# A four-layer image network on one core: an image pair split image by image, the steps of a split reordered, and sums, epsilon and warmers of later stages changed

**Trace summary.** One profiled execution on the slowest core, in us unless ns is written; L12 is line 12 of the kernel. 1 busy time (PEld: TensorE's weight loads), 2 busy tenths in 40 slices (PEclk: granted clock), 3 DMA queues, 4 the chain that ended last, 5 costly groups with the idle time before them and its releaser, 6 DMA issues.

```text
span 316.6 us, 5497 instructions
## 1 busy us (share of the span) xinstructions
PE 282.6 (89%) x2033; PEld 179.8 (57%) x2033; DVE 223.2 (71%) x397; ACT 171.6 (54%) x329; POOL 117.5 (37%) x107
## 2 busy tenths in 40 slices
PE   8997697949789987999999998999799999998996
PEld 8685333313233332433333456786799999756876
DVE  3969796838869996899998434347999145365795
ACT  7553886827588886788884130373183030484401
POOL 5000658636876779689875100013050000000000
PEclk9999887989979997999999999999989997999999
DMA  6633405190004500160000647930000000000001
GB/s 204 169 41 50 79 12 206 21 132 0 3 0 75 79 0 0 34 119 0 3 0 2 219 161 135 136 38 2 2 0 2 0 2 0 3 0 3 0 0 33
DMA packets 42332, 15.54 MB, mean 49 GB/s; under 512 B 39289, under 2 KB 40578, under 8 KB 42050
## 3 DMA queue, kind: packets, MB, share of 16 engines
q1 hardware_dynamic: 42306, 15.20, 23.1%
HBM read 8.24 MB, written 2.49 MB: 34 GB/s over the span
## 4 chain that ended last, share of the span: by engine, by line
PE 53%; DVE 24%; ACT 7%; POOL 6%; issue 6%; DMA 2%; SPq 1%; ACTq 0%; DVEq 0%
PE PS L1347 10%; PE PS L1565 8%; PE PS L1253 6%; DVE prod L774 6%; PE PS L1363 5%; POOL prod L547 4%; PE PS L1411 3%; ACT hat_x L1096 2%; DVE mhat L765 2%; ACT upper L1084 2%; PE PS L1694 2%; DMA rows<-parts 2%; PE PS L1333 2%; PE PS L1425 1%; PE PS L1334 1%
## 5 line engine op out<-in xcount | busy, mean ns | idle before, releaser
L774 DVE TENSOR_TENSOR prod<-PS,hat_x 128x1024 f32<-128x1024 f32 x72 | 87.4, 1215 | 7.4 <-PE PS L1347 6.8
L547 POOL TENSOR_TENSOR prod<-prod 128x512 f32<-128x512 f32 x62 | 78.7, 1273 | 34.7 <-DVE prod L774 34.5
L1347 PE MATMUL PS<-mhat,img 64*128 64x512 f32 (+1 forms) x320 | 84.3, 610 | 4.4 <-DVE prod L774 3.9
L1090 ACT ACTIVATE abs_x<-PS 128x512 f32<-128x512 f32 x72 | 42.9, 596 | 24.7 <-PE PS L1334 22.3
L1253 PE MATMUL PS<-idle 128*128 128x128 f32 x344 | 47.8, 296 | 1.0 <-POOL idle L526 1.0
L1253 PEld LDWEIGHTS PS<-idle 128*128 128x128 f32 x344 | 45.2, 210 | 3.8 <-issue 2.8
L765 DVE SCALAR_TENSOR_TENSOR mhat<-PS,upper 128x256 f32<-128x256 f32 x72 | 30.2, 419 | 17.2 <-ACT upper L1084 16.6
L1347 PEld LDWEIGHTS PS<-mhat,img 64*128 64x128 f32 x320 | 28.7, 197 | 23.6 <-issue 15.7
L1096 ACT ACTIVATE hat_x<-abs_x 128x1024 f32<-128x1024 f32 x36 | 38.2, 1061 | 0.0
L1333 PEld LDWEIGHTS PS<-rows,above 48*128 48x128 bf16 x72 | 6.9, 96 | 51.4 <-issue 46.2
L1333 PE MATMUL PS<-rows,above 48*128 48x256 bf16 x72 | 20.1, 280 | 15.0 <-ACT abs_x L1090 9.3
(11 more groups left out here) (298 smaller groups left out, 442.0 us busy)
## 6 DMA issues: line engine op xcount, KB each, us to landing
taps<-taps_dram SPq DMA_DIRECT2D x16, 120.0 KB, 4.2
cblock<-cblock_dram SPq DMA_DIRECT2D x1, 1585.5 KB, 6.5
mix<-mix_dram SPq DMA_DIRECT2D x1, 1462.0 KB, 7.0
taps_dram<-taps_half SPq DMA_DIRECT2D x4, 256.0 KB, 3.6
taps_dram<-taps_half SPq DMA_DIRECT2D x4, 224.0 KB, 2.4
deform<-deform_dram SPq DMA_DIRECT2D x1, 788.5 KB, 7.1
matrices<-m_plus_dram SPq DMA_DIRECT2D x4, 128.0 KB, 3.4
matrices<-m_minus_dram SPq DMA_DIRECT2D x4, 128.0 KB, 3.5
```

The costliest lines, as they stand in the source:

```text
L547: nc.gpsimd.tensor_tensor(prod[:, q % NPROD, k, :, 0], prod[:, q % NPROD, k, :, 0], prod[:, q % NPROD, k, :, 1], ALU.add).then_inc(both_re ...
L774: V.tensor_tensor(prod[:, q % NPROD, k].rearrange("p h s t -> p h (s t)"), PS[:, S1 + 2 * k:S1 + 2 * k + 2, :], hat_x[:, q % NBUF], ALU.mu ...
L1090: A.activation(abs_x[:, h], PS[:, X_REP, :], ACT.Abs).then_inc(abs_x_ready, 1)
L1347: last = M.matmul(PS[:, S1 + 2 * k + h, c0:c1], img[half, b, k, :], mhat[half, q % NBUF, c0:c1], start=True, stop=True)
```

**Timings so far.**

| what | us |
|---|---|
| time, median of 3 runs (lowest to highest) | 317.3 (314.68 to 317.88) |
| the profiled execution: its own time / span of the trace | 318.39 / 316.6 |
| busy: TensorE / VectorE / ScalarE / GpSimd | 282.6 / 223.2 / 171.6 / 117.5 |
| VectorE's 72 products (line 774): busy, mean of one, idle before them | 87.4, 1.215, 7.4 |
| VectorE's 72 tents (line 765): busy, mean of one, idle before them | 30.2, 0.419, 17.2, of which 16.6 ended by ScalarE's `upper` |
| GpSimd's 62 sums of pairs (line 547): busy, mean of one, idle before them | 78.7, 1.273, 34.7 |
| GpSimd's seven operations of one whole split | 0.79, 0.79, 0.78, 1.27, 0.74, 1.27, 0.75 |
| VectorE's idle time before the tent at 88.36 us (second split in the loop) | 2.68 |
| the scaling by 1/6 (line 860) at 201.01 us, the matmul that it releases (line 1458) | 0.43, starts at 201.58 |
| the transpose of the first half's sums (line 1518) at 217.97 us | 0.65 |

**Reference program.**

```python
x = x + deformable_conv(group_norm(x))   # layer 0
x = conv_block(x)                        # layer 1, ends in a hard swish
t = tokens(x)
t = t + linear_attention(ln(t))          # layer 2
t = t + spectral_ffn(ln(t))
t = t + softmax_attention(ln(t))         # layer 3
t = t + mixture_of_experts(ln(t))

# layer 0, for 8 groups g and 9 points p of each token:
mask = softmax(logits over the 9 points)
out  = sum_p mask * bilinear_sample(img_g, y_p, x_p)
# end of layer 1
hard_swish(z) = z * clip(z + 3, 0, 6) * (1/6)
# layer 2
ln(v) = (v - mean(v)) / sqrt(var(v) + 1e-5)
num/den = (q . cumsum(k v)) / (q . cumsum(k) + 1e-6)
```

**Change tried.**

- Loop: the second image pair becomes two units of one image each, begun at pairs 0 and 4. In every split GpSimd makes masks and masked rows one after the other behind the sums of the pair after the split's begin (before: two pairs after it, with a sum between them). Columns (`x`) are cast and subtracted ahead of rows (`my`), and the last of the lowest parts comes four pairs after the begin (before: five).
- End of layer 1 to layer 2: the hard swish's factor 1/6 is no longer applied by VectorE; the norm takes 36 times the epsilon, and the transposed tokens are scaled where ScalarE copies them.
- Linear attention: all sums are copied by ScalarE; before, the second half's denominators were copied by VectorE, ahead of its work on the first half.
- Warmers: 9 to 7 behind layer 1, 22 to 16 and 20 in the two transposes to channels.

The core of the diff (left out: declarations of tiles and semaphores):

```diff
-        UNITS = [(0, slice(0, TH)), (0, slice(TH, NB))] + [(bq, slice(0, NB)) for bq in range(1, BQ)]
+        UNITS = [(bq, ns) for bq in range(2) for ns in (slice(0, TH), slice(TH, NB))] + [(bq, slice(0, NB)) for bq in (2, 3)]
+        UNIT_OF = (0, 1, 2, 3, 4, 4, 5, 5)
...
-        SPLIT_AT = {0: 2, 8: 3, 17: 4}
+        SPLIT_AT = {0: 2, 4: 3, 8: 4, 17: 5}
...
                 else:
-                    sp.wait_ge(low_parts, 1 + b // B2)
+                    sp.wait_ge(low_parts, UNIT_OF[b])
                 if b >= RING:
...
             nc.gpsimd.memset(eps[:, 1:2], 1e-5).then_inc(eps_set, 1)
+            nc.gpsimd.memset(eps[:, 2:3], 36e-5).then_inc(eps_set, 1)
             nc.gpsimd.memset(picks[:], 0.0).then_inc(picks_zero, 1)
...
+            def x_left(u):
+                pool.wait_ge(high_parts, 2 * u - 1)
+                nc.gpsimd.tensor_tensor(x_of(rest[:, UNITS[u][1]]), x_of(points_of(u)), part_of(u, 0)[1],
+                                        ALU.subtract).then_inc(rest_ready, 1)
+
             def my_left(u):
-                pool.wait_ge(high_parts, 2 * u - 1)
+                pool.wait_ge(high_parts, 2 * u)
                 nc.gpsimd.tensor_tensor(my_of(rest[:, UNITS[u][1]]), my_of(points_of(u)), part_of(u, 0)[0],
...
-            def x_left(u):
-                pool.wait_ge(high_parts, 2 * u)
-                nc.gpsimd.tensor_tensor(x_of(rest[:, UNITS[u][1]]), x_of(points_of(u)), part_of(u, 0)[1],
-                                        ALU.subtract).then_inc(rest_ready, 1)
+            def x_lowest(u):
+                pool.wait_ge(mid_parts, 2 * u - 1)
+                nc.gpsimd.tensor_tensor(part_of(u, 2)[1], x_of(rest[:, UNITS[u][1]]), part_of(u, 1)[1],
+                                        ALU.subtract).then_inc(x_low, 1)
             def my_lowest(u):
-                pool.wait_ge(mid_parts, 2 * u - 1)
+                pool.wait_ge(mid_parts, 2 * u)
                 nc.gpsimd.tensor_tensor(part_of(u, 2)[0], my_of(rest[:, UNITS[u][1]]), part_of(u, 1)[0],
-                                        ALU.subtract).then_inc(my_low, 1)
-
-            def x_lowest(u):
-                pool.wait_ge(mid_parts, 2 * u)
-                nc.gpsimd.tensor_tensor(part_of(u, 2)[1], x_of(rest[:, UNITS[u][1]]), part_of(u, 1)[1],
                                         ALU.subtract).then_inc(low_parts, 1)
+            x_left(1)
             my_left(1)
-            x_left(1)
+            x_lowest(1)
             my_lowest(1)
-            x_lowest(1)
             for q in range(NCH):
...
                     from_best(SPLIT_AT[q])
-                if begun(q, 2):
-                    masks(SPLIT_AT[q - 2])
-                if begun(q, 3):
-                    my_left(SPLIT_AT[q - 3])
-                if begun(q, 5):
-                    x_lowest(SPLIT_AT[q - 5])
-                add_points(q, 1)
-                if begun(q, 2):
-                    masked_rows(SPLIT_AT[q - 2])
-                if begun(q, 3):
-                    x_left(SPLIT_AT[q - 3])
                 if begun(q, 4):
                     my_lowest(SPLIT_AT[q - 4])
+                add_points(q, 1)
+                if begun(q, 1):
+                    masks(SPLIT_AT[q - 1])
+                    masked_rows(SPLIT_AT[q - 1])
+                if begun(q, 2):
+                    x_left(SPLIT_AT[q - 2])
+                    my_left(SPLIT_AT[q - 2])
+                if begun(q, 3):
+                    x_lowest(SPLIT_AT[q - 3])
                 if q in PARITY_AT:
...
             V.scalar_tensor_tensor(cat[:], lin[:], 0.1, lin[:], ALU.mult, ALU.max).then_inc(conv_ready, 1)
-            step(hard_swish6(6, hid[:]))
-            V.tensor_scalar(tA[:], hid[:], 1.0 / 6.0, None, ALU.mult).then_inc(conv_ready, 1)
+            hard_swish6(6, hid[:]).then_inc(conv_ready, 1)
...
-            dve.wait_ge(pv2_ps, B // 2)
-            V.tensor_copy(sums[:, 1, T:N], PS[:, DEN2_BANK[1], 0:T]).then_inc(den_read, 1)
             dve.wait_ge(tT_ready, 1)
...
-            def cast_high(u, i):
+            def x_high(u):
+                act.wait_ge(mxy_ready, 2 if u == 1 else len(MXY))
+                A.activation(part_of(u, 0)[1], x_of(points_of(u)), ACT.Copy).then_inc(high_parts, 1)
+
+            def my_high(u):
                 act.wait_ge(points_ready, u)
-                A.activation(part_of(u, 0)[i], (my_of, x_of)[i](points_of(u)), ACT.Copy).then_inc(high_parts, 1)
-
-            def cast_mid(u, i):
-                act.wait_ge(rest_ready, 2 * u - 1 + i)
-                A.activation(part_of(u, 1)[i], (my_of, x_of)[i](rest[:, UNITS[u][1]]), ACT.Copy).then_inc(mid_parts, 1)
+                A.activation(part_of(u, 0)[0], my_of(points_of(u)), ACT.Copy).then_inc(high_parts, 1)
+
+            def x_mid(u):
+                act.wait_ge(rest_ready, 2 * u - 1)
+                A.activation(part_of(u, 1)[1], x_of(rest[:, UNITS[u][1]]), ACT.Copy).then_inc(mid_parts, 1)
+
+            def my_mid(u):
+                act.wait_ge(rest_ready, 2 * u)
+                A.activation(part_of(u, 1)[0], my_of(rest[:, UNITS[u][1]]), ACT.Copy).then_inc(mid_parts, 1)
...
             read_upper(0, 0)
-            cast_high(1, 0)
-            cast_high(1, 1)
+            x_high(1)
+            my_high(1)
             read_x(0, 1)
...
             column_hats(0)
-            cast_mid(1, 0)
-            cast_mid(1, 1)
+            x_mid(1)
+            my_mid(1)
             for slot in range(2):
...
                     exponent(SPLIT_AT[q - 1])
-                if begun(q, 3):
-                    cast_high(SPLIT_AT[q - 3], 1)
+                if begun(q, 2):
+                    x_high(SPLIT_AT[q - 2])
                 if begun(q, 4):
-                    cast_mid(SPLIT_AT[q - 4], 0)
+                    my_mid(SPLIT_AT[q - 4])
                 if q + AHEAD < NCH:
...
                 if begun(q, 2):
-                    cast_high(SPLIT_AT[q - 2], 0)
-                if begun(q, 4):
-                    cast_mid(SPLIT_AT[q - 4], 1)
+                    my_high(SPLIT_AT[q - 2])
+                if begun(q, 3):
+                    x_mid(SPLIT_AT[q - 3])
                 if q == NCH - 2:
...
             act.wait_ge(var2_ps, 1)
-            A.activation(tok_v[:], PS[:, 4, 0:NB * BQ], ACT.Sqrt, bias=eps[:, 1:2]).then_inc(std2_ready, 1)
+            act.wait_ge(eps_set, 3)
+            A.activation(tok_v[:], PS[:, 4, 0:NB * BQ], ACT.Sqrt, bias=eps[:, 2:3]).then_inc(std2_ready, 1)
             act.wait_ge(tT_ps, 1)
-            A.activation(tT[:], PS[:, 5, :], ACT.Copy).then_inc(tT_ready, 1)
+            A.activation(tT[:], PS[:, 5, :], ACT.Copy, scale=1.0 / 6.0).then_inc(tT_ready, 1)
             A.activation(unread[:], bn_std[:], ACT.Exp)
...
                 act.wait_ge(pv2_ps, 2 * (b2 + 1))
-                A.activation(sums[:, 0, b2 * T:(b2 + 1) * T], PS[:, NUM2_BANK[b2], 0:T], ACT.Copy).then_inc(num_read, 1)
-                if b2 == 0:
-                    A.activation(sums[:, 1, 0:T], PS[:, DEN2_BANK[0], 0:T], ACT.Copy).then_inc(num_read, 1)
+                for i, bank in enumerate((NUM2_BANK[b2], DEN2_BANK[b2])):
+                    A.activation(sums[:, i, b2 * T:(b2 + 1) * T], PS[:, bank, 0:T], ACT.Copy).then_inc(sums_read, 1)
...
                 act.wait_ge(pv3_ps, 2 * (b2 + 1))
-                A.activation(sums[:, 0, b2 * T:(b2 + 1) * T], PS[:, NUM3_BANK[b2], 0:T], ACT.Copy).then_inc(num_read, 1)
+                A.activation(sums[:, 0, b2 * T:(b2 + 1) * T], PS[:, NUM3_BANK[b2], 0:T], ACT.Copy).then_inc(sums_read, 1)
...
-            keep_clock(9)
+            keep_clock(7)
             pe.wait_ge(taps_read, 8)
             pe.wait_ge(conv_ready, 7)
-            M.matmul(PS[:, 3, :], e_("centre"), tA[:], start=True, stop=True).then_inc(centre2_ps, 1)
+            M.matmul(PS[:, 3, :], e_("centre"), hid[:], start=True, stop=True).then_inc(centre2_ps, 1)
             for n in range(NB):
-                last = M.transpose(PS[:, 5, n * P:(n + 1) * P], tA[:, n * P:(n + 1) * P], e_("ident"))
+                last = M.transpose(PS[:, 5, n * P:(n + 1) * P], hid[:, n * P:(n + 1) * P], e_("ident"))
             last.then_inc(tT_ps, 1)
...
             def turn2(b2):
-                pe.wait_ge(num_read, 2 + b2)
-                if b2 == 1:
-                    pe.wait_ge(den_read, 1)
+                pe.wait_ge(sums_read, 2 * (b2 + 1))
                 for i in range(2):
...
             def to_channels(v):
-                keep_clock(22)
+                keep_clock((16, 20)[v])
                 for n in range(NB):
...
             def turn_sums(b2):
-                pe.wait_ge(num_read, 4 + b2)
+                pe.wait_ge(sums_read, 2 * B2 + b2 + 1)
                 for h in range(TH):
```

More of the change, by code:

```diff
@@ L109, in conv_attn_hybrid @@
         idle = sb("idle", [P, P])
-        eps = sb("eps", [P, 2])
+        eps = sb("eps", [P, 3])
         xA = sb("xA", [P, N])
@@ L216, in conv_attn_hybrid @@
         unread = sb("unread", [P, len(CONVS)])
-        tA = sb("tA", [P, N])
```

(4 more changed lines are left out.)

**Predicted.** VectorE was taken to set the sampling loop's pace, losing time at the splits. From 317.3 us, 8.5 us in the loop and 2.9 us behind it came off, giving 305.9 us; predicted 305.5 us, range 300 to 311.

**After the run.** Change in run time: -4.9%.

The changed kernel takes 301.17 us (median of 4 runs, 299.35 to 302.11); the kernel before, run beside it, 317.59 us (4 runs, 314.68 to 319.95). The ratio is 0.9505, 95% interval 0.9418 to 0.9593: faster by 5.0%. Some executions of the kernel before fall into a slower state; every ratio and interval here leaves slow executions out, so none of them is the quotient of two medians. The profiled execution took 301.78 us, its trace spans 300.0 us (before 316.6 us), and busy time hardly changed: VectorE 221.1 us, ScalarE 171.7 us, GpSimd 118.5 us. What went is idle time.

What follows compares the result with a forecast made beforehand.

Steps and rivals of the forecast that it cites:

- The term for the loop: Sampling loop: stalls and load wait given back, less a charge for GpSimd's lag; about 8.5 us gained.
- three stalls that I counted at 6 us: Sampling loop: VectorE's 2.68 us waits before tents at three splits; about 2 us back at each, 6 us.
- One of the loop's causes: Sampling loop: third image's unit, half as large, ends a pair sooner, so its load lands in time; about 5 us.
- The wait for the third image's rows: Sampling loop: VectorE's 3.85 and 2.33 us waits for late rows and their load; about 5 of 6.2 us back.
- The charge of 2.5 us for a lagging GpSimd: Sampling loop: GpSimd lags, TensorE's column sums wait, the fourth split adds reductions; 2.5 us lost.
- The slower kernel that I named: Sampling loop: bunched GpSimd work delays sums 3 to 4 us in four splits, ending near 321 us; slower 0.02.
- the three terms: Behind the loop: scaling 0.7 us, denominators' copy 1.1 us, fewer warmers 1.1 us; together 2.9 us gained.
- the dropped scaling: Behind the loop: the scaling by a sixth goes; 0.7 us gained.
- the copy moved to ScalarE: Behind the loop: VectorE no longer waits for the copy at 219.47 us with the first half's sums; 1.1 us gained.
- The third term: Behind the loop: 44 warmers run to 270.23 us, input ready at 268.93 us; 32 end in time; 1.1 us gained.

**Why the prediction was right in sign and range, and short in size.**

I forecast 305.5 us, 300 to 311; the kernel took 301.17 us, against 317.59 us before. I summed 8.5 us in the sampling loop and 2.9 us behind it; the two traces show 13.25 us up to the end of layer 0 and 3.35 us behind it. The term for the loop was the one that was mis-sized: three stalls that I counted at 6 us gave 8.85 us, and the pair behind the second of them 1.77 us more. One of the loop's causes was also put in the wrong place.

**The main cause is the order of steps within a split.** GpSimd makes the masks and the masked rows one pair sooner, so ScalarE, which works in order, no longer stands at its row cast with VectorE's inputs queued behind it. With that move alone, made in the kernel before, the time fell to 0.9655 of it (interval 0.9573 to 0.9736), the three stalls of 2.68 us before VectorE's tents vanished, and the end of layer 0 came at 166.22 instead of 175.44 us. ScalarE's wait itself stands among the waits of the kernel before, from 36 to 130 us (total us, times, longest):

```profile
ACT parts L1104 <- POOL mxy L565: 8.1, 3, 2.9
```

After the change ScalarE waits for GpSimd at no split. The rest of the new order (columns ahead of rows, the last parts four pairs after the begin instead of five) together with the change's later stages then takes it to the full 0.95: of the loop's 13.25 us, 9.2 come with the early masks alone and about 4 with the rest of the order, which ends the split earlier. Which of the two moves in that rest brings them, no run shows.

**The price of a stall was set too low.** I counted 2 us back at each of the three stalls of 2.68 us. Measured from the first product of a pair to that of the next they gave 3.21, 2.73 and 2.91 us, as 6.17, 5.69 and 5.87 us all became 2.96 us. No new wait came in at these pairs. Part of the price was TensorE's clock. In the kernel before, in the second split, TensorE stood idle from 86 to 88 us and was then granted half its clock:

```profile
86.00:88.00 2.00, 0.00 (x0) 0.00 (x0) 0.00 (x0) 1.12 (x3) 2.00 (x3) 1.00 0.00 0
88.00:90.00 2.00, 1.80 (x10) 0.73 (x10) 1.64 (x3) 2.00 (x6) 1.32 (x3) 0.76 0.00 0
90.00:92.00 2.00, 2.00 (x12) 0.70 (x12) 1.80 (x3) 1.88 (x4) 2.00 (x3) 0.50 0.00 0
```

(stretch, length, busy us of TensorE's matmuls, its weight loads, VectorE, ScalarE and GpSimd, granted clock as a share of 2.4 GHz, DMA share, GB/s). At half clock, from 90.11 us, eight column-sum matmuls took 1.08 us; four us later, at full clock, eight took 0.64 us. The next step, from pair 12 to pair 13, took 5.32 us; after the change it took 3.55 us. Of these 1.77 us, 0.96 lie in an operation over 7 elements that took 1.14 us in the trace before and 0.18 us after, for a reason that no run shows, and 0.8 in the waits. Over 45 to 75, 75 to 105 and 105 to 130 us the clock was 0.89, 0.94 and 0.93 before; over all of it, it was 1.00 after. The Trainium skill, "TensorE: Matmul & The Clock Gate", Part 1 on the clock gate, says that the clock has a half and a full rate, and that idleness brings the half one and activity the full one. The trace agrees here: the 0.50 at 90 to 92 us follows a stretch, 86 to 88 us, without one matmul.

**The wait for the third image's rows went, but not for the reason that I gave first.** I put 5 of its 6.2 us down to a unit half as large that ends a pair sooner; 5.94 us came back (9.33 to 3.39 us from pair 7 to pair 8). The half size hardly matters: with the new order and both images split as one unit, the kernel takes 301.65 us, ratio 0.9506 against 0.9505, and that pair takes 3.68 us. With the two images split singly in the kernel before, in its old order of steps, the ratio is 0.9938 and 5.1 us of the wait stay. What counts is when the last parts are done, and that is set by the order: with only the masks moved, the load goes out at 59.27 us and VectorE still waits 6.9 us; with the whole new order it goes out at 56.47 us for the pair and at 55.94 us for the single image, and lands in time.

**The charge of 2.5 us for a lagging GpSimd was about right.** Its sums run late in the new order where both remainders of a split follow each other. The chain of waits after shows it behind the split begun at pair 8, as a row of GpSimd operations that ends in TensorE's column sums (line 1367) and its next matmul:

```profile
79.35 1.24 POOL rest L575
80.59 2.46 POOL prod L548 x2
83.05 0.71 POOL parts L580
83.76 1.23 POOL prod L548
85.00 1.23 POOL parts L585
86.23 1.24 POOL prod L548
87.51 0.64 PE PS L1367 x8
88.15 1.06 PE PS L1351 x4
```

Pair 14 to 15 takes 3.90 instead of 2.95 us, pair 23 to 24 3.92 instead of 3.08 us; with the early masks alone, without the rest of the order, that does not come (2.96 and 3.07 us). These two cost 1.8 us. The slower kernel that I named, with 3 to 4 us lost in each of four splits, did not come: the two single-image splits cost some 0.5 us (pair 5 to 6 takes 3.60 instead of 3.07 us), where VectorE makes the added split's sums and reciprocals, 0.46 and 0.25 us. The one begun at pair 0 ends at pair 4, which mixes two images and so has no sums for GpSimd to make.

**Behind the loop, 2.9 us were forecast and 3.35 us seen; the three terms came to 2.6 us, and one of them only because the clock was halved.** Counted from the end of layer 0, the dropped scaling brought VectorE's next waiting step forward by 0.48 us (0.7 forecast), and the copy moved to ScalarE brought its work on the first half's denominators forward by another 1.09 us (1.1 forecast). With the later stages put back alone, both are lost again, and the time from the end of layer 0 to the end of the kernel was 139.31 us against 137.81 us: 1.5 us.

The third term, 1.1 us for 44 warmers that outlast their successor's input, hangs on the granted clock. In the kernel before they ran at 0.50 for part of the way, took 6.46 us and ended 1.30 us past that input. At full clock, with the later stages put back, 44 took 5.16 us and ended 0.02 us past it, so there fewer warmers gain nothing. In the profiled execution of the changed kernel the clock fell under them as well:

```profile
248.00:250.00 2.00, 2.00 (x11) 2.00 (x11) 1.54 (x3) 0.00 (x0) 0.00 (x0) 0.53 0.00 0
250.00:252.00 2.00, 2.00 (x14) 2.00 (x13) 1.91 (x3) 0.00 (x0) 0.00 (x0) 0.62 0.00 0
```

Its 32 warmers took 5.41 us and ended only 0.25 us past their input. VectorE's next step behind them, `k`, before and after:

```profile
273.38 0.75 DVE L968 TENSOR_SCALAR k<-PS,mix 128x512 f32<-128x512 f32 x1 [4.45 <-PE PS L1595]
```

```profile
256.75 0.75 DVE L964 TENSOR_SCALAR k<-PS,mix 128x512 f32<-128x512 f32 x1 [3.42 <-PE PS L1597]
```

From the start of VectorE's `tok_n`, the warmers' successor's input, to that of `k` it is 5.14 us before and 4.11 us after, and 4.11 us too with 44 warmers at full clock. So the shorter row gave back 1.03 us in these two executions, as forecast.

That leaves about 0.8 us that no term forecast. They go with two stretches of half clock in the kernel before: one from 229 to 233 us, which the changed kernel does not have, and the start of the one from 262 to 267 us. The same later stages had both stretches in two traced kernels (141.16 and 141.20 us from the end of layer 0 to the end) and neither in two others (139.28 and 139.31 us). Whether the faster loop removes them, or chance, stays open.

**What to carry to other kernels.**

Where side work shares engines with a loop, first look for the in-order engine that waits for a piece of it: here one cast on ScalarE held VectorE three times, and moving two GpSimd operations one pair earlier gave 9.2 of the 16.6 us between the two traces without taking away any work. Making a unit smaller and finishing it sooner are two changes: test each alone before crediting either. Count a stall that leaves TensorE idle as more than its length, and read the granted clock before charging time to warmers: here the same shortening was worth 1.03 us at a halved clock and nothing at full clock.

**What was not expected of the hardware.**

The granted clock also fell while TensorE was busy without a gap. In the kernel before, every stretch of 2 us from 230 us on shows it busy for 2.00 us, and yet the clock was 0.77 at 262 to 264 us and 0.50 at 264 to 266 us. Just ahead of the fall stands a row of 32 matmuls with 32 columns each, 4.00 us from 259.96 us. The changed kernel has a fall behind the same row (0.53 at 248 to 250 us); with only the masks moved, and with the later stages put back, the row is the same and the clock stays at 1.00. By the rule of the Trainium skill, "TensorE: Matmul & The Clock Gate", Part 1, that idleness brings the half rate, TensorE's busy time would have kept the full rate here; the measured clock decides, and what brought it down stays open.

The fall at the start of the loop follows thin work. In the changed kernel TensorE was busy for 1.08 us of the 2 us from 26 us and for 0.62 us of the 2 us from 28 us; from 30 to 36 us the clock was 0.50, though TensorE was busy throughout. There it made eight warmers take 2.07 us that took 1.16 us before, and the first product came at 36.87 instead of 34.12 us. The kernel before had the same thin stretches (1.08 and 0.63 us), kept its clock there, and lost it from 38 to 42 us (0.50 to 0.69), behind a stretch with 0.39 us of matmuls. Both executions paid for this once near the loop's start, so that at pair 3 the changed kernel stood 1.8 us behind (product at 49.35 instead of 47.55 us); the 13.25 us are what is left after that. The changed loop with the later stages put back starts as late (pair 3 at 49.29 us); whether the new loop or chance sets where the clock falls there stays open.
